# Softmax stage of a graph network kernel: scans without a second pass, heads in four chunks

### What is the reference?

```python
logits = (q[dst] * k).sum(-1) / np.sqrt(dh)
seg_max = jax.ops.segment_max(logits, dst, num_segments=n)
ex = jnp.exp(logits - seg_max[dst])
denom = jax.ops.segment_sum(ex, dst, num_segments=n)
alpha = ex / denom[dst]
m = alpha[..., None] * v
out = jax.ops.segment_sum(m, dst, num_segments=n).reshape(n, D)
```

### What does the change do?

Only `softmax_3` is changed. Each scan is run once, from -1e30. For each partition it is worked out beforehand how far a carried value reaches from either end (`near`, two masks of 0 or -1e30 in bf16, laid into `keep.src`, which no later stage reads). After both scans of a head, one `scalar_tensor_tensor` for each direction adds the carry to the mask and takes the maximum with the scanned values, so 32 such operations take the place of 32 scans. The mask over slots outside a window, its load and its addition to the logits are left out. The 16 heads are worked on in four chunks of 4, with two buffers of maxima; GpSimd subtracts the maxima of chunks 0 to 2, and VectorE those of the last chunk in four pieces along the slots. ScalarE takes the exponential of each chunk, and of each piece of the last; the store goes out in the same four pieces. TensorE turns the ends of both directions of a chunk at once, and `run` is filled with -1e30 once.

```diff
@@ -2174,138 +2174,181 @@
 
 def softmax_3(nc, keep, dram, ins):
     ctx = ExitStack()
     st = Stage(nc, ctx, "sm")
-    HH = NH3 // 2
+    HQ, CQ = 4, NH3 // 4
+    PIECES = [(k * NS // 4, (k + 1) * NS // 4) for k in range(4)]
     with ctx:
         L = st.sb("L", [P, NS, LW])
-        M = st.sb("M", [P, NS * HH])
+        M = st.sb("M", [P, 2, NS * HQ])
         wall = st.sb("wall", [P, NS + 1])
-        edge, edgeT = st.sb("edge", [P, 2, HH]), st.sb("edgeT", [HH, 2, P])
-        run, carry = st.sb("run", [HH, P + 1]), st.sb("carry", [P, HH])
+        ends, endsT = st.sb("ends", [P, 2, 2, HQ]), st.sb("endsT", [HQ, 2, 2, P])
+        stop, stopT = st.sb("stop", [P, 2, HQ]), st.sb("stopT", [HQ, 2, P])
+        run, carry = st.sb("run", [HQ, 2, 2, P + 1]), st.sb("carry", [P, 2, 2, HQ])
         gate = st.sb("gate", [P, 1])
...
+        ps_s, ps_e, ps_c = st.ps("ps_s", [P, 512]), st.ps("ps_e", [P, 2, 512]), st.ps("ps_c", [P, 2, 512])
...
+        near = keep.src[:, 0:NS].bitcast(BF16)
+        to_left, to_right = near[:, 0:NS], near[:, NS:2 * NS]
 
         def halo(flat, off):
 
             return bass.AP(tensor=flat.tensor, offset=flat.offset + off, ap=[[NS, P], [1, NS + 1]])
 
-        dstf = dram.dstflat
-        dlf = dram.dlflat.rearrange("s e -> (s e)")
-        cur = M[:, 0:NS + 1]
-        prv = M[:, 2 * NS:3 * NS + 1]
-        out_of = M[:, 4 * NS:5 * NS + 1]
+        def of(c):
+            return M[:, c % 2, :].rearrange("p (e h) -> p e h", h=HQ)
+
+        def logits(c):
+            return L[:, :, c * HQ:(c + 1) * HQ]
+
+        cur, prv = M[:, 0, 0:NS + 1], M[:, 0, 2 * NS:3 * NS + 1]
         with nc.Block() as block:
             @block.sync
             def _(sp):
-                sp.dma_start(out_of, halo(dlf, 0)).then_inc(loaded, 16)
-                sp.dma_start(cur, halo(dstf, 1)).then_inc(loaded, 16)
-                sp.dma_start(prv, halo(dstf, 0)).then_inc(loaded, 16)
+                sp.dma_start(cur, halo(dram.dstflat, 1)).then_inc(loaded, 16)
+                sp.dma_start(prv, halo(dram.dstflat, 0)).then_inc(loaded, 16)
                 sp.dma_start(gate[:], ins["L3_gnn_ew_b"].partition_broadcast(P)).then_inc(loaded, 16)
                 sp.dma_start(L[:], dram.lg.rearrange("(p e) c -> p e c", p=P)).then_inc(l_in, 16)
-                sp.wait_ge(exped, 1)
                 sp.wait_ge(gated, 1)
-                sp.dma_start(dram.lg.rearrange("(p e) c -> p e c", p=P), L[:]).then_inc(stored, 16)
-                sp.wait_ge(stored, 16)
+                for k, (a, b) in enumerate(PIECES):
+                    sp.wait_ge(exped, CQ - 1 + k + 1)
+                    sp.dma_start(dram.lg.rearrange("(p e) c -> p e c", p=P)[:, a:b, :], L[:, a:b, :]).then_inc(stored, 16)
+                sp.wait_ge(stored, 16 * len(PIECES))
 
             @block.scalar
             def _(act):
-                act.wait_ge(loaded, 64)
+                act.wait_ge(loaded, 48)
                 act.wait_ge(l_in, 16)
                 nc.scalar.activation(L[:, :, NH3], L[:, :, NH3], ACT.Sigmoid, bias=gate[:]).then_inc(gated, 1)
-                act.wait_ge(shifted, 2)
-                nc.scalar.activation(L[:, :, 0:NH3], L[:, :, 0:NH3], ACT.Exp).then_inc(exped, 1)
+                for c in range(CQ - 1):
+                    act.wait_ge(shifted, c + 1)
+                    nc.scalar.activation(logits(c), logits(c), ACT.Exp).then_inc(exped, 1)
+                for k, (a, b) in enumerate(PIECES):
+                    act.wait_ge(parts_shifted, k + 1)
+                    nc.scalar.activation(logits(CQ - 1)[:, a:b, :], logits(CQ - 1)[:, a:b, :], ACT.Exp).then_inc(exped, 1)
 
...
+            @block.gpsimd
+            def _(pool):
+                for c in range(CQ - 1):
+                    pool.wait_ge(fixed, 2 * HQ * (c + 1))
+                    nc.gpsimd.tensor_tensor(logits(c), logits(c), of(c), ALU.subtract).then_inc(shifted, 1)
 
             @block.vector
             def _(dve):
-                n = [0]
-
-                def link(ins_):
-                    n[0] += 1
-                    ins_.then_inc(v, 1)
-                    dve.wait_ge(v, n[0])
-
-                dve.wait_ge(loaded, 64)
-
-                link(nc.vector.tensor_scalar(wall[:], out_of, 0.0, None, ALU.is_ge))
-                link(nc.vector.tensor_scalar(out_of, out_of, float(P - 1), None, ALU.is_le))
-                link(nc.vector.tensor_tensor(out_of, out_of, wall[:], ALU.mult))
-                link(nc.vector.tensor_tensor(wall[:], cur, prv, ALU.not_equal))
-                link(nc.vector.tensor_tensor(wall[:], wall[:], out_of, ALU.mult))
-                link(nc.vector.tensor_scalar(wall[:], wall[:], -BIG, None, ALU.mult))
-                link(nc.vector.tensor_scalar(out_of, out_of, -1.0, BIG, ALU.add, ALU.mult))
+                made = Chain(dve, walls, 7)
+                made.link(nc.vector.memset(run[:], -BIG))
+                dve.wait_ge(loaded, 48)
+                made.link(nc.vector.tensor_tensor(wall[:], cur, prv, ALU.not_equal))
+                made.link(nc.vector.tensor_scalar(wall[:], wall[:], -BIG, None, ALU.mult))
+
+                nc.vector.tensor_reduce(stop[:, 0, 0:1], wall[:, 0:NS], AX, ALU.min)
+                nc.vector.tensor_reduce(stop[:, 1, 0:1], wall[:, 1:NS + 1], AX, ALU.min)
+                made.link(nc.vector.tensor_tensor_scan(M[:, 1, 0:NS], wall[:, 0:NS], wall[:, 0:NS], 0.0, ALU.min, ALU.min))
+                made.link(nc.vector.tensor_tensor_scan(M[:, 1, NS:2 * NS][:, ::-1], wall[:, 1:NS + 1][:, ::-1],
+                                                       wall[:, 1:NS + 1][:, ::-1], 0.0, ALU.min, ALU.min))
+                made.link(nc.vector.tensor_copy(near, M[:, 1, 0:2 * NS]))
+                made.link(nc.vector.tensor_copy(stop[:, :, 1:HQ], stop[:, :, 0:1].broadcast_to([P, 2, HQ - 1])))
+                made.end()
                 dve.wait_ge(l_in, 16)
-                link(nc.vector.tensor_tensor(L[:, :, 0:NH3], L[:, :, 0:NH3],
-                                             out_of[:, 0:NS].unsqueeze(2).broadcast_to([P, NS, NH3]), ALU.add))
-                turn = [0]
-
-                def cross(reverse, mh):
-
-                    end = 0 if reverse else NS - 1
-                    link(nc.vector.tensor_copy(edge[:, 0, :], mh[:, end, :]))
-                    walls = wall[:, 1:NS + 1] if reverse else wall[:, 0:NS]
-                    link(nc.vector.tensor_reduce(edge[:, 1, 0:1], walls, AX, ALU.min))
-                    nc.vector.tensor_copy(edge[:, 1, 1:HH], edge[:, 1, 0:1].broadcast_to([P, HH - 1])
-                                          ).then_inc(edges_ready, 1)
-                    turn[0] += 1
-                    dve.wait_ge(edges_turned, turn[0])
-                    link(nc.vector.tensor_copy(edgeT[:], ps_e[0:HH, 0:2 * P].rearrange("p (j e) -> p j e", j=2)))
-                    link(nc.vector.memset(run[:], -BIG))
-                    if reverse:
-                        t = nc.vector.tensor_tensor_scan(run[:, 0:P][:, ::-1], edgeT[:, 1, ::-1], edgeT[:, 0, ::-1],
-                                                         -BIG, ALU.add, ALU.max)
-                    else:
-                        t = nc.vector.tensor_tensor_scan(run[:, 1:P + 1], edgeT[:, 1, :], edgeT[:, 0, :], -BIG,
-                                                         ALU.add, ALU.max)
-                    t.then_inc(run_ready, 1)
-                    dve.wait_ge(carry_turned, turn[0])
-                    link(nc.vector.tensor_copy(carry[:], ps_c[:, 0:HH]))
-
-                for half in range(2):
-                    mh = M[:].rearrange("p (e h) -> p e h", h=HH)
-                    lh = L[:, :, half * HH:(half + 1) * HH]
-
-                    def forward(initial):
-                        for h in range(HH):
-                            link(nc.vector.tensor_tensor_scan(mh[:, :, h], wall[:, 0:NS], lh[:, :, h], initial(h),
-                                                              ALU.add, ALU.max))
-
-                    def backward(initial):
-                        for h in range(HH):
-                            link(nc.vector.tensor_tensor_scan(mh[:, ::-1, h], wall[:, 1:NS + 1][:, ::-1],
-                                                              mh[:, ::-1, h], initial(h), ALU.add, ALU.max))
-
-                    forward(lambda h: -BIG)
-                    cross(False, mh)
-                    forward(lambda h: carry[:, h:h + 1])
-                    backward(lambda h: -BIG)
-                    cross(True, mh)
-                    backward(lambda h: carry[:, h:h + 1])
-                    link(nc.vector.tensor_tensor(lh, lh, mh, ALU.subtract))
-                    dve.sem_inc(shifted, 1)
+                scan, fix = Chain(dve, scanned, 2 * HQ), Chain(dve, fixed, 2 * HQ)
+
+                def scans(c):
+
+                    scan.start(c)
+                    if c >= 2:
+                        dve.wait_ge(shifted, c - 1)
+                    m, x = of(c), logits(c)
+                    for h in range(HQ):
```

(104 more changed lines are left out.)

### Where does the old version spend its time?

How to read it: one execution, slowest core, us unless ns; L and a number is a source line. 1 busy time by engine, 2 the same in 40 slices (tenths; PEclk the granted TensorE clock), 3 DMA queues, 4 the chain that set the end, 5 groups by cost and what they waited for, 6 DMA issues and landing times. The chain is left out here.

```text
span 14450.7 us, 262703 instructions
## 1 busy us (share of the span) xinstructions
PE 9794.0 (68%) x50536; PEld 8196.2 (57%) x50537; DVE 9465.3 (66%) x33123; ACT 4386.3 (30%) x11428; POOL 9225.1 (64%) x8713
## 2 busy tenths in 40 slices
PE   3566665798777774444444444589999999951886
PEld 1555555545666664444444444467777777741775
DVE  4667676766555555555555555567777788777777
ACT  2111111341000001111111111356666666631663
POOL 2777777104777774888888888357777777730113
PEclk9888889997555555666666666899999999975998
DMA  5444444354333333555555555545555555542885
GB/s 184 126 128 129 128 128 127 93 201 144 107 107 107 107 107 105 69 70 70 70 70 70 70 70 70 145 133 146 145 145 145 145 146 146 145 126 84 203 203 130
DMA packets 2083984, 1748.41 MB, mean 121 GB/s; under 512 B 655223, under 2 KB 1809496, under 8 KB 2069466
## 3 DMA queue, kind: packets, MB, share of 16 engines
q0 software_dynamic: 485696, 722.14, 24.9%
q1 hardware_dynamic: 1534746, 966.58, 23.7%
q10 hardware_dynamic: 63360, 57.70, 1.4%
HBM read 1281.70 MB, written 525.27 MB: 125 GB/s over the span
## 5 line engine op out<-in xcount | busy, mean ns | idle before, releaser
L1465 POOL DMA_INDIRECT scratch_side<-e_sums,e_index x1760 | 2773.6, 1576 | 549.4 <-issue 523.1
L1182 POOL DMA_INDIRECT e_msg<-scratch_hw,e_gidx x1760 | 1676.6, 953 | 1322.8 <-ACT e_gidx L1220 786.7
L580 POOL DMA_INDIRECT e_kv<-scratch_kv,e_gidx x1760 | 1730.9, 983 | 688.4 <-issue 512.9
L1960 POOL DMA_INDIRECT e_skv<-scratch_skv,e_gidx x1760 | 1751.9, 995 | 646.8 <-issue 542.8
L1480 PE MATMUL e_ps_j<-e_same,e_collect 128*128 128x128 f32 x3520 | 899.0, 436 | 1791.0 <-DVE e_same L1531 1791.0
L1480 PEld LDWEIGHTS e_ps_j<-e_same,e_collect 128*128 128x128 f32 x3520 | 770.0, 322 | 1911.1 <-DVE e_same L1531 1669.2
L1997 PE MATMUL e_ps_h<-l_kvq,e_spread 128*128 x3520 | 1508.6, 510 | 106.8 <-issue 58.0
L1210 PE MATMUL e_ps_a<-e_msg,e_collect 128*128 128x128 f32 x3520 | 904.0, 439 | 651.1 <-issue 365.9
L614 PE MATMUL e_ps_a<-e_vals,e_collect 128*128 128x152 f32 x3520 | 665.7, 340 | 894.1 <-DVE e_vals L701 892.5
L1210 PEld LDWEIGHTS e_ps_a<-e_msg,e_collect 128*128 128x128 f32 x3520 | 785.6, 328 | 685.6 <-issue 389.9
L614 PEld LDWEIGHTS e_ps_a<-e_vals,e_collect 128*128 128x128 f32 x3520 | 553.1, 217 | 1006.8 <-issue 552.3
(11 more groups left out here) (329 smaller groups left out, 23245.9 us busy)
## 6 DMA issues: line engine op xcount, KB each, us to landing
e_srow<-scratch_srcrow SPq DMA_DIRECT2D x440, 256.0 KB, 3.4
scratch_v<-e_vo SPq DMA_DIRECT2D x440, 256.0 KB
s_vin<-scratch_v SPq DMA_DIRECT2D x440, 256.0 KB, 3.0
scratch_hw<-m_hw SPq DMA_DIRECT2D x98, 1024.0 KB, 4.2
e_attr<-scratch_attr SPq DMA_DIRECT2D x1760, 34.0 KB
scratch_attr<-in_attr SPq DMA_DIRECT2D x68, 832.0 KB
e_dlr<-scratch_dlrow SPq DMA_DIRECT2D x440, 128.0 KB, 3.3
e_dlr<-scratch_dlrow ACTq DMA_DIRECT2D x440, 128.0 KB, 3.1
```

Of the source, the lines that this page charges most:

```text
L580: pool.indirect_dma_start(out=kv[:, b % KB, u, :], out_offset=None, in_=dram.kv, in_offset=bass.IndirectOffsetOnAxis(ap=gidx[:, b // KB, b ...
L1182: pool.indirect_dma_start(out=msg[:, b % KB, u, :], out_offset=None, in_=dram.hw, in_offset=bass.IndirectOffsetOnAxis(ap=gidx[:, b // KB, ...
L1465: pool.indirect_dma_start(out=dram.side[u], out_offset=bass.IndirectOffsetOnAxis(ap=index[:, b % KB, u:u + 1], axis=0), in_=sums[:, b % KB ...
L1960: pool.indirect_dma_start(out=skv[:, b % B3, u, :], out_offset=None, in_=dram.skv, in_offset=bass.IndirectOffsetOnAxis(ap=gidx[:, b // B3, ...
```

### How long did it take before?

| what | value |
|---|---|
| time, median of 3 runs | 14493.53 us (14491.27 to 14494.07) |
| the profiled execution | 14452.47 us, span 14450.7 us |
| busy share: PE, DVE, ACT, POOL | 68%, 66%, 30%, 64% |
| softmax stage: first DVE instruction to the next stage's first | 12855.89 to 13280.64 us |
| logits landed in SBUF | 12891.3 us |

### Faster or slower?

The kernel needs nearly the same time, 0.40% less.

The changed kernel takes 14434.69 us (median of 6 runs, 14433.06 to 14443.36) against 14493.8 us (6 runs): 59.1 us less, ratio 0.9960 (95% interval 0.9949 to 0.9970). Forecast were 14376 us, 117 us less, and a range that ends at 14402 us. The direction was right, half of the gain is missing.

The account below looks back on a forecast made before the run. The prediction took VectorE to bound the softmax stage, whose every lost microsecond shortens the kernel. Its terms summed to 272 us against 389, 117 us less, giving 14376 us, range 14355 to 14402 us.

Parts of the forecast that it names:

- The stage bounds the kernel and VectorE bounds the stage: Softmax stage: alone between two barriers, so its savings come off the end; VectorE busy nearly throughout its 389.3 us.
- One load fewer: Loading of the softmax stage: may bring about 2 us more, which the extra issues may take back.
- 32 scans, the mask and two large subtractions go, 32 scans stay at 3.83 us: VectorE path: 32 of 64 scans, mask addition (29.49 us) and both subtractions removed; four chunks of 8 scans give 124 us.
- A join operation was put at 2.05 us: VectorE joins: one pass over 1760 elements, sized from 2.03 us for 1792; 8 take 16.4 us.
- Three joins on the path: VectorE in the softmax stage: three joins of 16.4 us each count on the path, 49 us.
- The stretch from the third join to the store: End of the stage: chunk 2's subtraction (16 us), its exponential (5.9) and the first piece's (1.5), 23.4 us.
- the exponentials were put at 5.9 and 1.5 us: End of the stage: exponential of chunk 2 at 5.9 us, of the last chunk's first piece at 1.5 us.
- The join of the last chunk was to hide behind GpSimd's subtraction of the chunk before it: End of the stage: join of chunk 3 hides behind GpSimd's subtraction of chunk 2, 16 us.
- Two waits of 16 us for GpSimd: Chunks 2 and 3 reuse buffers of chunks 0 and 1, so VectorE sits through two GpSimd subtractions: 32 us.
- 8 ns an element: Way to a slower kernel: GpSimd takes 56 us a chunk, +120 us, joins slow too; 14530 us; chance of slower 0.01.
- The store in four pieces takes as long as the whole: End of the stage: four pieces move the same bytes as before, 38 us.
- transposes and small copies: Softmax stage path: these come to about 5 us.

### Why the forecast gain came only by half

The kernel was forecast to become 117 us faster and became 59.1 us faster. There are two main causes. VectorE's new join operations (the `scalar_tensor_tensor` operations that take the carried value into the scanned maxima) take 3.35 us and not 2.05, which costs about 39 us. And VectorE stands still for the whole of a GpSimd subtraction behind which the last of four joins was to be hidden, 15.4 us. Together they are nearly all of the gap between the 272 us forecast for the stage, from the landing of the logits to the next stage, and the 327.4 us measured.

- **The stage bounds the kernel and VectorE bounds the stage: right.** From the landing of the logits the stage became 61.9 us shorter, and the kernel 59.1 us. One load fewer was to bring about 2 us more: the time from the stage's first transfer to that landing fell by 2.5 us, from 46.4 to 43.9.
- **32 scans, the mask and two large subtractions go, 32 scans stay at 3.83 us: right.** They took 3.826 us, and the masks for the carries were ready 18.5 us before the logits landed.
- **A join operation was put at 2.05 us, by an operation of the kernel before over 1792 elements (2.03 us): this term was mis-sized.** It took 3.35 us at the median. That operation read and wrote elements 4 bytes apart; the maxima of one head lie 16 bytes apart. With the maxima laid out head by head a join operation took 2.05 us; with the masks in f32 instead of bf16 it stayed at 3.38 us. Three joins on the path took 81.1 us, not 49: 32 us. The stretch from the third join to the store took 46.8 us; without the 15.4 us of standing still that is 31.4, 8 us more than the 23.4 forecast. It is the fourth join (27.0 us, as the others), then the subtraction and the exponential of the first piece, 2.0 us each. With a fast join it would be, by an estimate from rows of the same trace, GpSimd's subtraction (15.6 us), the exponential behind it (7.1) and that of the first piece (2.0), 24.7 us: so some 7 of the 8 us are the join's, and 1 is that the exponentials were put at 5.9 and 1.5 us. The Trainium skill, "SBUF — State Buffer", section "Door 1: The DMA port swizzle", says that SBUF has lines of 16 bytes, that at least two accesses to the same line are needed for full rate, and that each access which goes to a new line pays a penalty; by that, f32 values packed four to a line are free and one per line is not. The two layouts agree, at 2.05 and 3.35 us for 1760 elements. The scans do not show it, 3.824 and 3.826 us; at 2.17 ns an element they are slower than the slow join operation at 1.90, which may cover it, but no run tests that.
- **The join of the last chunk was to hide behind GpSimd's subtraction of the chunk before it: this step failed.** They ran one after the other. The last join took 42.43 us, the others 27.0, all of the difference in one operation of 18.66 us that sat through a subtraction of 15.59 us. With every subtraction on VectorE no join operation took over 3.44 us, and the stage fell from 327.4 to 303.2 us. With the third chunk joined before the last is scanned, so that scans stood beside GpSimd, a scan took 19.02 us instead of 3.83. The Trainium skill, "SBUF — State Buffer", section "Who interferes with whom", says that a VectorE instruction with two inputs in SBUF and a GpSimd instruction that reads SBUF need the same port, and that the one which starts first has it for the whole instruction. Each of these runs agrees, also where VectorE was first and GpSimd's subtraction grew from 15.58 to 19.16 us. I had named contention only as a way to a slower kernel, as joins at a lower rate beside GpSimd, and not as a full stop that takes the overlap out of the sum.
- **Two waits of 16 us for GpSimd: right.** They were 15.77 and 15.76 us. The price that I held against the forecast for GpSimd's subtraction, 8 ns an element, did not come: it was 15582/7040 = 2.2 ns.
- **The store in four pieces takes as long as the whole: right.** 38.6 us from its issue to the next stage against 38.2.

The sum, in the forecast's own terms, measured and forecast: scans 123.4 and 124 us, three joins 81.1 and 49, transposes and small copies 6.0 and 5, two waits 31.5 and 32, third join to store 46.8 and 23.4, store and barrier 38.6 and 38. Measured they add up to 327.4 us; the forecast's add up to 271.4, which it gives as 272. The range was set as if only GpSimd's rate were uncertain. The rate of the join operation rested on one row with another access pattern, and that should have widened it.

What is not settled: which of the two accesses to the maxima, the read or the write, pays for the step of 16 bytes in a join operation. The subtractions only read the maxima, and they became slower when that read took a wide step (2.0 to 3.3 us on VectorE), so a read alone can cost; whether the write does too was not tried. Nor were the two remedies, maxima laid out head by head and no subtraction on GpSimd, run together.

### What carries over to other kernels?

An operation's rate is taken from a row with the same step in bytes between elements, not from the same operation alone; a layout that serves one reader may charge another, so count every reader. Work moved from VectorE to GpSimd is only hidden behind VectorE operations that do not compete with it: if those read two tensors in SBUF, count both durations one after the other, and give GpSimd nothing that VectorE does itself in less time than it would stand blocked. A blocked instruction shows as busy, so compare the longest with the median of its group.

### What did the runs show of the hardware that was not expected?

- The size of the blocked operation did not matter: a scan over 4 partitions and 128 elements took 15.46 us beside GpSimd instead of 0.41 us. A copy out of PSUM that overlapped the start of the same subtraction kept its 0.41 us, and the subtraction its 15.58 us.
- A scan costs 2.17 ns an element (3826/1760) whether it writes with a step of 16 or of 4 bytes, while the join operation goes from 1.90 to 1.17 ns.
- GpSimd pays for the layout too: its subtraction of 7040 elements took 15.6 us with the maxima packed and 20.4 us with the four heads of a slot 7040 bytes apart; VectorE's of 1760 elements 2.0 and 3.3 us.
